# Key heads of a delta-rule decoder layer: norm rows, products and sums of one head placed ahead of a later head's projection in TensorE's loop

**Trace summary.** One profiled execution on the slowest core, in us unless ns is written; L12 is line 12 of the kernel. 1 busy time (PEld: TensorE's weight loads), 2 busy tenths in 40 slices (PEclk: granted clock), 3 DMA queues, 4 the chain that ended last, 5 costly groups with the idle time before them and its releaser, 6 DMA issues.

```text
span 2422.6 us, 52808 instructions
## 1 busy us (share of the span) xinstructions
PE 2188.9 (90%) x15709; PEld 1577.9 (65%) x15709; DVE 1936.6 (80%) x2871; ACT 1425.3 (59%) x3032; POOL 1084.3 (45%) x1200
## 2 busy tenths in 40 slices
PE   6989999979988999989899999899889999578886
PEld 3654777765746777756547777656467777377674
DVE  4998788857997888758987888579978887689996
ACT  3867555546865555548675555468655555136665
POOL 0540555531612555515405555416125555466661
PEclk9999999979999999979999999799999999689997
DMA  1115111111142121211151111111431111301000
GB/s 36 47 48 189 45 59 59 61 53 45 41 142 96 61 61 61 69 34 45 43 193 46 61 61 61 53 44 41 139 98 61 61 59 56 111 22 32 24 14 16
DMA packets 170295, 154.14 MB, mean 64 GB/s; under 512 B 13648, under 2 KB 145296, under 8 KB 170192
## 3 DMA queue, kind: packets, MB, share of 16 engines
q1 hardware_dynamic: 167888, 150.78, 19.8%
q10 hardware_dynamic: 2304, 2.10, 0.2%
HBM read 115.08 MB, written 37.75 MB: 63 GB/s over the span
## 4 chain that ended last, share of the span: by engine, by line
PE 70%; DVE 14%; issue 8%; ACT 5%; POOL 1%; DMA 1%; DVEq 1%; SPq 0%; ACTq 0%; POOLq 0%
PE ps L1173 12%; PE ps L1248 9%; PE ps L1357 8%; PE ps L1300 8%; PE ps L1344 6%; PE ps L1336 5%; PE ps L1314 5%; PE ps L1161 5%; PE ps L1350 3%; DVE ps L1941 2%; PE ps L1309 2%; DVE arena L856 2%; ACT arena L613 1%; PE ps L2058 1%; PE ps L1189 1%
## 5 line engine op out<-in xcount | busy, mean ns | idle before, releaser
L984 DVE SCALAR_TENSOR_TENSOR arena<-ps,convwb,arena 128x508 f32<-128x508 f32 (+2 forms) x384 | 283.9, 739 | 21.0 <-DVE arena L984 1.2
L469 POOL TENSOR_TENSOR diag<-gam,kkm x208 | 159.9, 769 | 289.4 <-ACT arena L630 151.8
L519 POOL TENSOR_TENSOR gl<-arena,gh 128x512 fp32r<-128x512 f32 x128 | 163.8, 1280 | 278.0 <-ACT gh L713 278.0
L713 ACT CAST gh<-arena 128x512 fp32r<-128x512 f32 x128 | 79.3, 619 | 338.0 <-DVE arena L1020 338.0
L856 DVE SCALAR_TENSOR_TENSOR arena<-ps,convwb,arena 128x508 f32<-128x508 f32 (+2 forms) x384 | 255.2, 733 | 8.3 <-ACT arena L613 8.3
L1173 PE MATMUL ps<-xh,wh 128*128 128x512 f32 x512 | 227.0, 443 | 21.6 <-DVE wl L878 14.0
L456 POOL TENSOR_TENSOR wl<-w_raw,wh 128x256 fp32r<-128x256 f32 x128 | 95.1, 743 | 319.8 <-ACT wh L592 319.8
L1300 PE MATMUL ps<-arena 32*32 32x224 f32 (+3 forms) x4096 | 217.0, 311 | 8.7 <-DVE arena L975 8.7
L1008 DVE TENSOR_TENSOR arena<-arena,ps 32x512 f32<-32x512 f32 x128 | 88.9, 694 | 157.1 <-PE ps L1314 157.1
L1173 PE MATMUL ps<-xl,wh 128*128 128x512 f32 x512 | 206.6, 404 | 0.0
L1173 PE MATMUL ps<-xh,wl 128*128 128x512 f32 x512 | 204.6, 400 | 0.0
(11 more groups left out here) (241 smaller groups left out, 5558.0 us busy)
## 6 DMA issues: line engine op xcount, KB each, us to landing
w_raw<-in_L_attn_W_qkv SPq DMA_DIRECT2D x256, 128.0 KB, 2.4
zs_scratch<-diag SPq DMA_DIRECT2D x64, 512.0 KB, 2.7
arena<-zs_scratch SPq DMA_DIRECT2D x128, 256.0 KB, 2.9
wo<-in_L_attn_W_out SPq DMA_DIRECT2D x128, 128.0 KB, 2.0
diag<-in_L_attn_W_z SPq DMA_DIRECT2D x64, 128.0 KB, 2.3
w_raw<-in_L_attn_W_z SPq DMA_DIRECT2D x32, 128.0 KB, 2.4
zw<-in_L_attn_W_z SPq DMA_DIRECT2D x32, 128.0 KB, 2.3
gam<-in_x SPq DMA_DIRECT2D x4, 512.0 KB, 4.4
```

Of the source, the lines that this page charges most:

```text
L469: pool.tensor_tensor(diag[q, bass.ds(kh * 2 * GB, 2 * GB), :].rearrange("p (h b) t -> p h b t", h=2), gam[q, bass.ds(2 * kh, 2), :, q], kk ...
L519: pool.tensor_tensor(gl, g32, gh.bitcast(F32), ALU.subtract).then_inc(c_low, 1)
L984: nc.vector.scalar_tensor_tensor(acc, bank(2, GB, P)[:, :, 0:P - tap], convwb[:, tap, bass.ds(2 * kh + h + 2 * KH, 1)], acc, ALU.mult, ALU ...
```

**Starting point.**

- time, median of 3: 2425.03 us (2424.85 to 2428.54)
- profiled execution, its own time: 2424.33 us
- its span in the trace: 2422.6 us
- TensorE matmuls busy: 2188.9 us, 90%
- VectorE busy: 1936.6 us, 80%
- ScalarE busy: 1425.3 us, 59%
- GpSimd busy: 1084.3 us, 45%
- chain that ended last: TensorE 70%, VectorE 14%, issue 8%, ScalarE 5%
- mean granted TensorE clock: 0.951 of full

**Computes.**

```python
mixed_qkv = hidden_states @ W_qkv
mixed_qkv = _causal_conv1d(mixed_qkv, conv_w, conv_b)      # 4 taps
mixed_qkv = mixed_qkv * jax.nn.sigmoid(mixed_qkv)          # SiLU
query = mixed_qkv[..., :key_dim].reshape(B, S, 16, 128)
key = mixed_qkv[..., key_dim:2 * key_dim].reshape(B, S, 16, 128)
q = _l2norm(q) * (1.0 / Dk ** 0.5)     # x * rsqrt(sum(x * x) + eps)
k = _l2norm(k)
# per step t of the scan
state = state * jnp.exp(g_t)[..., None, None]
kv_pred = jnp.einsum('bhk,bhkv->bhv', k_t, state)
delta = b_t[..., None] * (v_t - kv_pred)
state = state + jnp.einsum('bhk,bhv->bhkv', k_t, delta)
out_t = jnp.einsum('bhk,bhkv->bhv', q_t, state)
```

**Modification.** In TensorE's loop over the key heads the projection of head n + 2 moves from the front of a head's turn to its end. The norm rows of head n - 1, the products and the sums of head n now stand in front of it. No other engine's list, no buffer and no semaphore changes.

```diff
                 with pe.Fori(1, KH // 2 - 1) as j:
                     for i in range(2):
-                        project(i, k0 + 2 * j + i + 2)
                         norm_rows(k0 + 2 * j + i - 1)
                         products(k0 + 2 * j + i)
                         sums(k0 + 2 * j + i)
+                        project(i, k0 + 2 * j + i + 2)
                 norm_rows(k0 + KH - 3)
                 products(k0 + KH - 2)
                 sums(k0 + KH - 2)
```

**Forecast.** TensorE, all but full in the loop before, was to be bound by a chain of waits through ScalarE's in-order list. 181 us for the chain gave 2606 us, and 36 us for the clock gave 2642 us, range 2595 to 2700.

**Effect.** New time over old: 1.112, so slower.

| | before | after |
|---|---|---|
| time, median | 2425.22 us | 2696.63 us (2695.49 to 2698.39) |
| ratio, 95% interval | | 1.112 (1.1103 to 1.1137) |
| span of the profiled execution | 2422.6 us | 2695.9 us |
| mean granted TensorE clock | 0.951 | 0.918 |
| TensorE matmuls busy | 2188.9 us, 90% | 2303.5 us, 85% |

The kernel became 271.4 us slower, 5.65 us on average for each of the 48 heads in TensorE's loop. VectorE and ScalarE did the same work in a longer span. The timeline of one head after the change shows where it went (start, us, engine, line, operation, [idle before <-releaser]; TensorE and ScalarE between the end of one projection and the start of the next).

The account below looks back on a forecast made before the run.

Parts of the forecast that it names:

- The chain and its length: TensorE's key-head loop: each head becomes one chain from projection to next projection, 9.46 us, 3.78 above 5.68, 181 us in all.
- The norm rows: In TensorE's loop, norm rows behind the projection need ScalarE's copy of head n - 1; no separate time charged.
- The clock: TensorE pauses some 3.5 us per head; 1.2 GHz behind three in four pauses costs about 1 us each, 36 us.
- The other side: TensorE's waits for copies fall into existing waits for taps or split weights; head stays 5.68 us, 2425 us; chance 0.02.

**Why the prediction was right, and which term was too small.**

**Main cause.** The change took away the work that covered ScalarE. With the products in front of the projection, each head of the loop became one chain: projection, rounding of weights, tap 0, copies, SiLU, products, sums, next projection. ScalarE takes its list in order and begins it only when the projection ends, TensorE's products then wait for the SiLU near the end of that list, and of ScalarE's list only the square still runs beside the products. This cost 184 of the 271 us: with TensorE's pauses filled by idle matmuls, so that its clock stayed at 1.00, the kernel took 2610.65 us against 2427.07 before. The other 86 us are TensorE's clock behind the pauses.

**The chain and its length: right.** The prediction read the chain off the exit of TensorE's loop in the trace of before, where the projection of the last head is already followed by the products of the next one: 3.97 us from the one to the other, then products, sums and projection, 9.46 us in all, 181 us over 48 heads. With the pauses filled, and so the clock at full, a head took 9.44 us and the kernel 184 us more than before. That ScalarE's order makes the chain was shown by moving its copies in front of the rounding, within the loop: a head fell from 9.4 to 8.7 us and the kernel, with its pauses filled in both cases, from 2610.65 to 2582.23.

**The norm rows: right in not being charged for the wait written beside them.** After the change the trace gives the norm rows 2.86 us of idle time per head and the products 0.34 to 0.59. With the norm rows alone moved in front of the projection the kernel took 2455.34 us, 28 more than before, because products and sums again cover the rounding and tap 0. The rows wait first and so the wait is listed at them; the products need the SiLU, which stands behind the same copies in ScalarE's list. With the copies moved in front of the rounding the rows found them done, and a head still took 8.7 us.

**The clock: right in kind, too small.** The prediction expected about 1 us a head behind three pauses in four, 36 us. Measured were 86 us. It had taken 2 us at half clock as the price of a pause, and a pause in four as free. Both were too little. The stretch before the loop from which it took the 2 us lasted longer in the same trace, as the matmuls of 0.63 us show, where the same form takes 0.39 at full clock:

```profile
67.18 0.63 PE L1173 MATMUL ps<-xl,wh 128*128 128x512 f32 x1
...
69.74 0.63 PE L1173 MATMUL ps<-xl,wh 128*128 128x512 f32 x1
```

From 67.18 to 70.37 these are some 3 us; 3 us at half clock cost 1.5, and behind all 48 pauses that would have been 72 us, an estimate from these rows. After the change all eleven heads behind the loop's first show the products at 3.16 to 3.78 us in each of the four groups, where at full clock they take 1.89 to 1.99, so every such pause brought the low clock, and it fell on the products; in some heads it reached into the sums and the next projection (one head of 11.99 us with a mean clock of 0.72). Over the whole kernel the products' busy time rose from 121.6 to 197.8 us and that of the sums from 40.9 to 51.4, together 87 us. The Trainium skill, page "TensorE: Matmul & The Clock Gate", section "HAM oscillation — how this bites in real kernels", describes a loop in which each wait for a DMA puts TensorE back to half clock and the next matmuls pay for it. The trace agrees for these waits for ScalarE, with a granted clock of 0.56 on the products and 1.00 on the projection behind them.

**The sum.** 2425 + 181 + 36 gave 2642 us; 2425 + 184 + 86 is 2695, and 2696.63 was measured. The direction held, and the range (2595 to 2700) held by 3 us only, because the clock's term was less than half of what it measured; that the time still lay inside owes something to luck.

**The other side: did not come.** For an unchanged time the new waits would have had to fall into waits that were there already. Before, TensorE had 48.71 us of matmuls in a stretch of 50 us of this loop, so there were next to none to fall into.

**What to carry to other kernels.**

In a loop of engines that each take their list in order, the place of an instruction that depends on nothing recent is what hides the others' time: ask, for each pair of neighbours in the new order, which engine's whole list now lies between them, and look at the loop's entry or exit, where the new order may run already, as here, and its length can be read. A wait is listed at the first instruction that meets it; what that instruction costs shows when it alone is moved. Where TensorE comes to pause in each turn, price the work behind the pause at half clock as well, beginning with the instructions that come first after it.

**What the runs showed of the hardware.**

In eleven of the loop's twelve turns in each group TensorE fell from 2.4 to 1.2 GHz, although matmuls were busy for some 7.4 of 10.9 us of a turn. In three turns in a row it had paused for 2.86 us, made 0.44 to 0.69 us of transposes and paused again for 0.34 to 0.59 us before the products; on the products of the first of these turns the granted clock was 0.56. Filling these pauses with 26 matmuls of 256 columns a turn, whose results are not used, kept the clock at 1.00 there and made the kernel 86 us faster than the same order without them.
